# The turn from the scan phase to the sorted experts: order of SyncE's loads, and where the table's scratch lies

## The diff under test

SyncE no longer waits for the table and the last scatter before it loads the second phase's weights. It waits for what still reads the memory that they overwrite: the last gating of the scan, the last sums, the rows of the second norm, the last store of `h`. The waits for table and scatter stand behind those loads. The table's scratch moves from `state`, `decay` and `work_a` to `c_ring`. The first four tiles' fetches, with the wait for the blanks, go ahead of the third phase's weights; the later tiles' fetches stay behind them.

```diff
-        wide = lambda t: flat(t)[:, 0:NT * E].rearrange("p (s e) -> p s e", e=E)
-        small = flat(work_a)
+        wide = lambda i: flat(c_ring)[:, i * NT * E:(i + 1) * NT * E].rearrange("p (s e) -> p s e", e=E)
+        small = flat(c_ring)[:, 3 * NT * E:]
...
-        t_cmp, t_a, t_b = wide(state[0]), wide(decay[0]), wide(decay[1])
+        t_cmp, t_a, t_b = wide(0), wide(1), wide(2)
...
-            sp.wait_ge(tab.sem, TAB_STEPS)
-            sp.wait_ge(x_saved.sem, 16 * TC * LAST)
+            sp.wait_ge(gated.sem, LAST)
+            sp.wait_ge(summed.sem, UB * LAST)
+            sp.wait_ge(n2.xn.sem, TC * LAST)
             sp.wait_ge(h_saved.sem, 16 * LAST)
             for w, dst in ((w1, w1_sb), (w2, w2_sb)):
...
+            sp.wait_ge(tab.sem, TAB_STEPS)
+            sp.wait_ge(x_saved.sem, 16 * TC * LAST)
+
             def load3(dst, src):
...
             for e in range(E):
                 row = sp.value_load(tail[0:1, e:e + 1], min_val=e * ROWS, max_val=e * ROWS + NB * T)
                 sp.dma_start(x_sorted[bass.ds(row, P), :], blank[:]).then_inc(filled.sem, 16)
+            sp.wait_ge(filled.sem, 16 * (FILLS + E))
+
+            def load_tile(s, i):
...
+            for s in range(AHEAD):
+                load_tile(s, s)
             for vec, dst in ((bv, bv_sb), (bo, bo_sb), (gate_b, gate_b_sb)):
                 load3(dst[:], vec.rearrange("(o n) -> o n", o=1).to_broadcast([P, vec.shape[0]]))
...
             load3(f2_sb[:], f2.rearrange("e i d -> i e d"))
-            sp.wait_ge(filled.sem, 16 * (FILLS + E))
-
-            def load_tile(s, i):
...
-            for s in range(AHEAD):
-                load_tile(s, s)
             tile_turns(sp, turn, [None])
```

More of the change, by code:

```diff
@@ L653, in _, with turn @@
                 sp.dma_start(x_sorted[bass.ds(row, P), :], blank[:]).then_inc(filled.sem, 16)
+            sp.wait_ge(filled.sem, 16 * (FILLS + E))
+            def load_tile(s, i):
+                row = sp.value_load(table_r[0:1, bass.ds(s, 1)], min_val=0, max_val=E * ROWS)
+                if not early(s, AHEAD):
+                    sp.wait_ge(xt_tr.sem, xt_tr.at(s, 1 - AHEAD))
+                    sp.wait_ge(xt_num_c.sem, xt_num_c.at(s, 1 - AHEAD))
+                sp.dma_start(xt_in[i][:], x_sorted[bass.ds(row, P), :]).then_inc(xt_loaded[i].sem, 16)
+            def turn(s, i, last):
+                if last is None:
+                    load_tile(s + AHEAD, i)
+            for s in range(AHEAD):
+                load_tile(s, s)
             for vec, dst in ((bv, bv_sb), (bo, bo_sb), (gate_b, gate_b_sb)):
```

## What the kernel has to compute

```python
h = tok_ref(x, W_emb, W_pos)                       # gather and add
h = h + ssm_ref(_layernorm(h), ...)                # selective scan, 384 x 64 states
h = h + moe_ref(_layernorm(h), router_w, router_b, w1, w2, w3)
h = h + attn_ref(_layernorm(h), W_qkv, ...)        # 12 heads
h = h + gated_ref(_layernorm(h), gate_weight, ...) # 8 experts, 2 of them per token, and a shared one

def moe_ref(hidden_states, ...):                   # each token goes to its one best expert
    route = softmax(hidden_states @ router_w + router_b)
    max_prob, max_ind = max(route), argmax(route)
    for e in range(8):
        oe = silu(xe @ w1[e]) * (xe @ w2[e]) @ w3[e]      # w1, w2: 192 x 512; w3: 512 x 192
        out = out + where(max_ind == e, oe, 0)
    return out.astype(bfloat16) * max_prob
```

## The kernel as it stood

| | |
|---|---|
| time, median of 3 runs | 6718.81 us (6717.53 to 6724.35) |
| profiled execution: its own time, its span | 6713.62 us, 6711.7 us |
| busy PE, DVE, ACT, POOL | 87%, 77%, 73%, 67% |
| chain that ended last | POOL 43%, PE 22%, issue 18%, DVE 7%, DMA 4% |
| DMA, mean over the span | 60 GB/s |
| mean granted TensorE clock | 0.963 of full speed |

### Its profile

How to read it: one execution, slowest core, us unless ns; L and a number is a source line. 1 busy time by engine, 2 the same in 40 slices (tenths; PEclk the granted TensorE clock), 3 DMA queues, 4 the chain that set the end, 5 groups by cost and what they waited for, 6 DMA issues and landing times.

```text
span 6711.7 us, 115066 instructions
## 1 busy us (share of the span) xinstructions
PE 5850.8 (87%) x40310; PEld 4551.9 (68%) x40311; DVE 5178.7 (77%) x5126; ACT 4895.1 (73%) x9266; POOL 4504.2 (67%) x2936
## 2 busy tenths in 40 slices
PE   6889899898898998988989989839968888888888
PEld 5788788887888888888888888826623434343434
DVE  4888998998999989989899898912256666676764
ACT  5999899898998998999989989903324444544444
POOL 4999999999999999999999999912202222222223
PEclk9999999999999999999999999969978999999999
DMA  1111121121111111112112122131122212223120
GB/s 52 67 70 71 68 73 65 66 73 63 71 71 65 75 62 71 73 63 71 66 70 74 62 71 71 68 95 37 36 54 41 51 40 47 53 35 58 32 55 8
DMA packets 174288, 405.30 MB, mean 60 GB/s; under 512 B 18304, under 2 KB 133248, under 8 KB 140944
## 3 DMA queue, kind: packets, MB, share of 16 engines
q1 hardware_dynamic: 163920, 377.74, 18.7%
q0 software_dynamic: 9792, 20.10, 1.0%
HBM read 348.56 MB, written 49.22 MB: 59 GB/s over the span
## 4 chain that ended last, share of the span: by engine, by line
POOL 43%; PE 22%; issue 18%; DVE 7%; DMA 4%; ACT 3%; SPq 1%; POOLq 0%; DVEq 0%; ACTq 0%
POOL state L832 39%; PE psW L2126 3%; PE psW L1945 3%; POOL b_diag L836 2%; DMA ks<-parts_dram 2%; DVE neg_max L1587 2%; DMA parts_dram<-parts 2%; PE psW L2130 2%; ACT pT L1214 2%; PE psY L1955 1%; PE psW L2141 1%; PE psB L2152 1%; POOL x_sorted L845 1%; PE psC L2152 1%; DVE state L1321 1%
## 5 line engine op out<-in xcount | busy, mean ns | idle before, releaser
L832 POOL TENSOR_TENSOR state<-state,c_ring 128x1024 f32<-128x1024 f32 x1536 | 3653.7, 2402 | 290.6 <-DVE state L1321 287.5
L1321 DVE TENSOR_TENSOR_SCAN state<-decay,psD 128x1024 f32<-128x1024 f32 x1536 | 3417.6, 2271 | 326.3 <-PE psD L1744 199.1
L1002 ACT ACTIVATE decay<-dt,a_neg 128x511 f32<-128x511 f32 x3072 | 2037.1, 712 | 312.1 <-DVE state L1321 310.5
L1743 PE MATMUL psD<-ident,dT 128*128 128x128 f32 x9216 | 1571.9, 281 | 337.4 <-DVE state L1321 326.1
L1013 ACT ACTIVATE dT<-uT,bT 128x384 f32<-128x384 f32 x3072 | 1706.0, 605 | 0.0
L1753 PE MATMUL psYT<-ident,state 128*128 128x128 f32 x12288 | 1630.4, 277 | 59.1 <-POOL state L832 41.1
L1753 PEld LDWEIGHTS psYT<-ident,state 128*128 128x128 f32 x12288 | 1415.5, 143 | 89.3 <-POOL state L832 78.4
L1743 PEld LDWEIGHTS psD<-ident,dT 128*128 128x128 f32 x9216 | 1110.0, 144 | 515.0 <-DVE state L1321 413.2
L1744 PE MATMUL psD<-b_diag,uT 128*128 128x128 f32 x6144 | 1212.9, 280 | 0.0
L1744 PEld LDWEIGHTS psD<-b_diag,uT 128*128 128x128 f32 x6144 | 952.6, 196 | 0.0
L788 POOL TENSOR_TENSOR rstd<-vare,neg_half 128x4 f32<-128x4 f32 x32 | 32.6, 1018 | 820.1 <-DVE vare L1307 820.1
(11 more groups left out here) (324 smaller groups left out, 7055.1 us busy)
## 6 DMA issues: line engine op xcount, KB each, us to landing
c_ring<-c_dram SPq DMA_DIRECT2D x256, 1024.0 KB, 4.7
parts_dram<-parts SPq DMA_DIRECT2D x32, 576.0 KB, 5.7
qs<-parts_dram SPq DMA_DIRECT2D x96, 192.0 KB, 6.0
ks<-parts_dram SPq DMA_DIRECT2D x96, 192.0 KB, 6.3
xt_in<-x_sorted SPq DMA_DIRECT2D x72, 96.5 KB, 1.9
h_in<-h_dram SPq DMA_DIRECT2D x17, 384.0 KB, 3.4
y_in<-y_tok SPq DMA_DIRECT2D x17, 384.0 KB, 4.1
w_sb<-w SPq DMA_DIRECT2D x4, 1536.0 KB, 19.8
```

Of the source, the lines that this page charges most:

```text
L832: pool.tensor_tensor(state[v % STATES][:], state[v % STATES][:], by, ALU.mult).then_inc(weighed.sem, 1)
L1002: last = act.activation(decay[v % DECAYS][:, j, 1:T], dt[par][:, m, 1:T], ACT.Exp, scale=a_neg[:, m, n:n + 1])
L1321: dve.tensor_tensor_scan(flat(state[v % STATES]), flat(decay[v % DECAYS]), flat(psD[v % 2]), 0.0, ALU.mult, ALU.add).then_inc(scanned.sem, 1)
L1743: pe.transpose(psD[v % 2][:, j, c * P:(c + 1) * P], dT[n % DRIVES][:, c, m * P:(m + 1) * P], ident[:])
```

## Forecast, written ahead of the run

SyncE's serial queue was taken to bound the start of the experts: 4428.9 + 1.5 + 9.4 + 4 + 3 = 4447, 49 us earlier, less 6 for the scatter, leaves 43. Forecast 6676 us, range 6662 to 6693.

## Timing with the edit

New time over old: 0.9931, so faster.

The changed kernel takes 6673.60 us (median of 4 runs, 6668.56 to 6681.87), against 6720.83 us for the kernel before (median of 4, 6717.53 to 6724.35): 47.2 us less. The ratio is 0.9931, with a 95% interval of 0.9915 to 0.9947, so 36 to 57 us less. The profiled execution took 6668.56 us, with a span of 6666.7 us.

What follows compares the result with a forecast made beforehand.

Steps and rivals of the forecast that it cites:

- Main cause: Between scan and experts, all is serial in SyncE's queue; weights' 33.3 us of issue move beside router, scatter and table.
- The toll on the scatter: Last scatter before the table: its four DMAs share the DMA engines with the early weights, priced at 6 us.
- From table to first tile: After the table at 4428.9: 1.5 us, blanks 9.4, their landing 4, one tile fetch 3, giving 4447.
- The weights' transfer: Second phase's weights: 9.4 MB at about 215 GB/s, some 44 us, landing near 4442, just ahead of the first tile.
- The step that failed: Start of tile loop: four tiles at 5.4 us and a slow first cover the 24 later loads; at most 2 us.
- The way to a slower end: Scatter waits 30 us, blanks 10, fifth tile starves 25: 65 us against 49 gained, 6735 us; chance of slower 0.02.

## Afterwards

### Why the prediction was right, and where it was off

**Main cause, as forecast.** The gain comes from SyncE's in-order queue, which was the path from the first phase to the second. Before, SyncE issued the experts' weights (33.3 us) only once the table was done, then the blank tiles, then 24 loads for the third phase (15.6 us), then the first tile's rows. The change runs the weights' issue beside the router, the scatter and the table, and puts the 24 loads behind the first four fetches. The turn, from the last scatter's issue to the first tile's transpose, fell from 82.4 to 33.8 us, so by 48.7; the tile loop behind it grew from 394.9 to 400.2 us. Together they gained 43.4 us of profiled time. The prediction said 43, all of it in the turn and none given back in the loop. The mechanism is as forecast; that the sum comes so close is luck, as shown below.

**Both parts, each alone.** Moving only the weights took 27.6 us from turn and loop together, and 27.9 from the turn: 33.3 us of issue off the path, less 5.4 us by which the scatter landed later. Moving only the fetches took 13.0 us, and 19.9 from the turn: 15.6 us of issue and about 5 us less behind other loads' backlog (the first rows land in 2.1 us instead of 7.1), less about 1 us, since the 24 loads no longer cover the wait for the blanks; the loop gave 6.9 us back. The prediction had added the two without trying them apart; they do add, to 40.6 of 43.4 us.

**The toll on the scatter**, the later landing of its rows beside the weights' transfers, was put at 6 us. It is 5.6 (8.07 - 2.48 us from issue to landing). With the weights held back until the scatter was done, it landed in 2.62 us and the kernel lost 16.9 us of turn and loop, so the toll is the right thing to pay. The Trainium skill, "DMA: Bandwidth & Descriptors", section "Queues, rings and completion order", says that each DMA engine takes turns packet by packet between the queues that have work for it. The trace agrees: the scatter, which goes out from GpSimd's queue, landed in 8.07 us, while the weights' own big loads took 20.8 us (their median) in SyncE's. The same section has the descriptors of one queue consumed in order on each engine, and that is how the fetches behave: issued from SyncE behind the third phase's weights they took 6.7 to 7.6 us, behind nothing big about 2.

**From table to first tile**, the prediction added 1.5 us, 9.4 for the blanks, 4 for their landing and 3 for the fetch: 17.9. It is 13.3 us (4437.63 to 4450.91): the first blank's issue starts after 1.0, the blanks' issue takes 8.05 us without a full queue ahead, the next fetch leaves 2.2 us after it, and its rows are there in 2.1. These terms were too large by 4.6 us, which is most of why the first tile came 48.7 us sooner and not 43.

**The weights' transfer**, put at 44 us for 9.4 MB and so just short of being the limit, never was one. The blanks and the first fetch did not wait for it, and the first products follow the second transpose without a wait for weights. The rate of 215 GB/s on which it rested holds for only part of the transfer: from 4430 to 4440 us it is 315 GB/s.

**The step that failed** is the claim that the first four tiles' work covers the 24 later loads, so that the fifth tile costs at most 2 us. The loop got 5.3 us longer. The fetch of the fifth tile's rows left at about the forecast clock time (4469.7, in an execution whose turn began 3.2 us later; 4467 was said), but what counts is the time since the first transpose. The forecast's own times give 14 us (4467 against 4447 + 6 for the first tile); it was 18.8. The 24 loads' issue took 15.9 us of it, and the issue of the four fetches ahead of them (4.06 us in all, half of it behind the first transpose) had no term in the forecast. Then the rows took 6.7 us to land behind the later weights, which that step left out too, so they came at 25.5 us. They were wanted sooner than "four tiles and a slow first one" suggests: before the change the fifth transpose stood 22.0 us behind the first, since TensorE transposes the fifth tile ahead of the second tile's last products. An estimate from these numbers: with the fetch at 14 us the rows would have come at 20.7, in time.

Of the 5.3 us, 3.0 are the late fifth transpose, 1.7 the next interval, in which TensorE's granted clock had dropped to 0.57 after the standstill, and 0.5 lie before it. With six fetches ahead of the later loads instead of four the loop took 395.5 us, and with eight 400.0 (there the ninth tile starved instead). So the cause is the fetch's place in SyncE's queue. The later loads hold 3.55 MB by their sizes in the trace, and not the 4.3 MB of the prediction; no step rests on it.

**Luck.** The turn gained 5.7 us more than the 43 forecast, the loop lost 5.3 us where the sum had nothing (and the text allowed 2), and the two errors nearly cancel. The median time fell by 47.2 us rather than 43; its interval (36 to 57) holds both, and the rest of the program varies by several microseconds from one execution to the next, so the 4 us are not explained.

**The way to a slower end** (scatter 30 us late behind nearly all the weights, blanks 10 us behind them, the fifth tile starved for 25 us) had two of three places right and the sizes too large: 5.6 us for the scatter, nothing for the blanks (they land 1.8 us after issue), 5.3 for the fifth tile.

### What to carry to other kernels

An engine that issues DMAs in order is a path of its own: write down what it issues between two phases, how long each issue takes with the queue as full as it will be, and what each really has to wait for. Loads that only need old buffers dead go out before the wait for data-dependent results, and small fetches that start the next phase go ahead of large loads that nobody wants yet. Where a prefetch loop follows, place the large block where it delays no fetch past its use: too early starves the tile behind it, and too late starves one further on, since the queue has waited for buffers in between.

### What the runs showed of the hardware

- A TensorE standstill of 2.88 us inside a busy stretch was followed by a slice of 4 us at a mean granted clock of 0.57, and cost 1.7 us beyond the wait itself (one tile interval of 7.09 us instead of 5.39). The same two places of the loop in the kernel with six fetches ahead show 1.00 throughout. Three more kernels show it: after standstills of 2.63, 2.98 and 4.50 us the slice's clock was 0.63, 0.59 and 0.50, and the next interval 6.86, 6.96 and 7.69 us.
- SyncE needed 32.7 to 34.5 us to issue the same eight weight loads in every kernel, whether beside the scatter or alone. Most of this is not the cost of issuing. The first four loads are of one size (1536 KB), and in the kernel before they took (chain of waits: start us, us, what)

```profile
4428.90 0.34 SPq L640
4429.28 0.53 SPq L640
4429.85 0.54 SPq L640
4430.43 6.38 SPq L640
```

  Only from the fourth on does an issue take several microseconds, with the DMA engines' share at about 1; likewise the first blank took 1.73 us to issue right behind the weights and 0.37 where SyncE had stood before it. So it looks held back by the loads already queued; how many or how much a queue takes was not tested.
- The first phase, whose instructions are the same in all of these kernels, took from 4414.0 to 4437.0 us in seven profiled executions. That is half of what the change gains, and its cause stays open; a difference of 5 us could only be seen in the stretch where it arises.
